# The first gate's sum over partitions: from TensorE's product with ones to one GpSimd instruction

## What was changed

GpSimd runs `partition_all_reduce` on the 128x512 partial sums as soon as they are complete, and writes the sum to all partitions of `gates[:, 1]`, which holds nothing else until the second gate is formed at the end. TensorE's product, ScalarE's copy, and the waits that kept the transposes off that bank are gone. VectorE's first two gate steps, at heads 23 and 24, read `gates[:, 1]` instead of `mod_acc[:, L_GA]`.

```diff
--- before.py
+++ after.py
@@ -155,7 +155,6 @@
         rms_bank, rk_bank = bank[3], bank[2]
         s_bank, t_bank, o_bank, sum_bank, v_bank = bank[0:2], bank[2:4], bank[4], bank[5], bank[6:8]
         o_last = bank[1]
-        gate_bank = t_bank[(GATE_STEP + 1) % 2]
         x1_bank = bank[6:8]
         h2_bank = bank[0:3] + bank[4:5]
         rank_bank, gate2_bank, mod2_bank = bank[0], bank[3], bank[5]
@@ -186,8 +185,8 @@
         s_mm, max_done, negmax_done, exp_done, inv_done, prob_ready = (
             sem("s_mm"), sem("max_done"), sem("negmax_done"), sem("exp_done"), sem("inv_done"), sem("prob_ready"))
         t_mm, pT_copied, pv_mm, o_ready, o_lo = sem("t_mm"), sem("pT_copied"), sem("pv_mm"), sem("o_ready"), sem("o_lo")
-        mod2_weighed, gate_mm, gate_copied, gate_sign, gate_size, gate_ready, mod2_mm, mod2_ready = (
-            sem("mod2_weighed"), sem("gate_mm"), sem("gate_copied"), sem("gate_sign"), sem("gate_size"), sem("gate_ready"), sem("mod2_mm"), sem("mod2_ready"))
+        mod2_weighed, gate_summed, gate_sign, gate_size, gate_ready, mod2_mm, mod2_ready = (
+            sem("mod2_weighed"), sem("gate_summed"), sem("gate_sign"), sem("gate_size"), sem("gate_ready"), sem("mod2_mm"), sem("mod2_ready"))
         bo_gated, x_bo_ready, gate2_mm = sem("bo_gated"), sem("x_bo_ready"), sem("gate2_mm")
         out_gated = sem("out_gated")
         rank_mm, rank_ready = sem("rank_mm"), sem("rank_ready")
@@ -311,6 +310,8 @@
             pool.wait_ge(const_ready, 2)
             nc.gpsimd.affine_select(out=ident[:], in_=ident[:], compare_op=ALU.not_equal, fill=1.0, base=0,
                                     pattern=[[-1, P]], channel_multiplier=1).then_inc(const_ready, 1)
+            pool.wait_ge(mod2_weighed, KT * (L_GA + 1))
+            nc.gpsimd.partition_all_reduce(gates[:, 1], mod_acc[:, L_GA], P, bass.bass_isa.ReduceOp.add).then_inc(gate_summed, 1)
 
         @block.scalar
         def _(act):
@@ -446,9 +447,6 @@
                     copy_pT(n + 1)
                 if n + AHEAD - 1 < H:
                     normalise(n + AHEAD - 1)
-                if n == GATE_STEP + 1:
-                    act.wait_ge(gate_mm, 1)
-                    nc.scalar.activation(mod_acc[:, L_GA], gate_bank[:, :], ACT.Copy).then_inc(gate_copied, 1)
                 if n + WV_SLOTS < CHUNKS:
                     hi_wv(n + WV_SLOTS)
                 if n + AHEAD < H:
@@ -681,11 +679,11 @@
 
             def gate_step(n):
                 if n == GATE_WORK[0]:
-                    dve.wait_ge(gate_copied, 1)
-                    sign_gate(gates[:, 0], mod_acc[:, L_GA]).then_inc(gate_sign, 1)
+                    dve.wait_ge(gate_summed, 1)
+                    sign_gate(gates[:, 0], gates[:, 1]).then_inc(gate_sign, 1)
                 if n == GATE_WORK[1]:
                     dve.wait_ge(gate_sign, 1)
-                    size_gate(mod_acc[:, L_GA], gates[:, 0], mod_acc[:, L_GA]).then_inc(gate_size, 1)
+                    size_gate(mod_acc[:, L_GA], gates[:, 0], gates[:, 1]).then_inc(gate_size, 1)
                 if n == GATE_WORK[2]:
                     dve.wait_ge(gate_size, 1)
                     join_gate(gates[:, 0], mod_acc[:, L_GA]).then_inc(gate_ready, 1)
@@ -889,8 +887,6 @@
             def transposes(n):
                 pe.wait_ge(prob_ready, n + 1)
                 after(pe, pT_copied, n - 1)
-                if n == GATE_STEP + 3:
-                    pe.wait_ge(gate_copied, 1)
                 for k in range(TT):
                     last = nc.tensor.transpose(t_bank[n % 2][:, k * P:(k + 1) * P], prob[n % PROBS][:, k * P:(k + 1) * P], ident[:])
                 last.then_inc(t_mm, 1)
@@ -930,11 +926,6 @@
                         last.then_inc(x1_mm, 1)
                 if n < H - 1:
                     last.then_inc(wo_mm, 1)
-
-            def sum_gate():
-                pe.wait_ge(mod2_weighed, KT * (L_GA + 1))
-                pe.wait_ge(pT_copied, GATE_STEP + 2)
-                mm(gate_bank[:, :], ones[:], mod_acc[:, L_GA], start=True, stop=True).then_inc(gate_mm, 1)
 
             def mod2_columns():
                 pe.wait_ge(mod2_weighed, 4 * KT)
@@ -996,8 +987,6 @@
                 weigh(n)
                 if n:
                     project(n - 1)
-                if n == GATE_STEP:
-                    sum_gate()
             add_part()
             project(H - 1)
```

## The program it belongs to

```python
mod = (_silu(c) @ wmod).reshape(4, 6, 1, 512)
sa, ca, ga, sb, cb, gb = (mod[:, i] for i in range(6))
ga = (2 * (ga >= 0) - 1) * jnp.maximum(jnp.abs(ga), 0.25)
gb = (2 * (gb >= 0) - 1) * jnp.maximum(jnp.abs(gb), 0.25)
h = _layernorm(x) * (1 + ca) + sa
x = x + ga * attention(h)       # 32 heads of 128, RMS norm on q and k, float32
h = _layernorm(x) * (1 + cb) + sb
x = x + gb * ffn_with_lora(h)
```

## Baseline

| | |
|---|---|
| Median of 3 runs | 217.13 us (216.29 to 217.35) |
| The profiled execution's own time | 216.63 us |
| Its span on the slowest core (core 5) | 214.8 us |
| Spans of the 8 cores | 211.6 to 214.8 us |
| TensorE busy | 206.6 us (96%) |
| VectorE busy | 158.7 us (74%) |
| ScalarE busy | 134.0 us (62%) |
| GpSimd busy | 0.9 us, 8 instructions |
| Chain that ended last | TensorE 90%, DMA 4%, VectorE 2%, ScalarE 1% |

### One profiled run, no edit

One profiled execution on the slowest core, in us unless ns is written; L12 is line 12 of the kernel. 1 busy time (PEld: TensorE's weight loads), 2 busy tenths in 40 slices (PEclk: granted clock), 3 DMA queues, 4 the chain that ended last, 5 costly groups with the idle time before them and its releaser, 6 DMA issues.

```text
span 214.8 us, 4101 instructions; the slowest of 8 cores (211.6 to 214.8 us)
## 1 busy us (share of the span) xinstructions
PE 206.6 (96%) x1346; PEld 185.9 (87%) x1346; DVE 158.7 (74%) x412; ACT 134.0 (62%) x313; POOL 0.9 (0%) x8
## 2 busy tenths in 40 slices
PE   6499999999999999999999999999999999999995
PEld 6499999999999999998878887888888888876874
DVE  1757657776839878966477988798898889875585
ACT  5013644464416545637698988989989899787430
POOL 1000000000000000000000000000000000000000
PEclk9859999999999999999999999999999999999999
DMA  5999499899998898039485879957968632233001
GB/s 167 282 289 321 145 301 317 262 253 316 223 316 254 238 334 313 3 64 250 180 276 153 187 184 252 292 178 226 294 175 234 247 99 66 85 98 98 3 0 49
DMA packets 17156, 43.08 MB, mean 200 GB/s; under 512 B 2160, under 2 KB 2672, under 8 KB 16496
## 3 DMA queue, kind: packets, MB, share of 16 engines
q1 hardware_dynamic: 16992, 42.82, 66.4%
q10 hardware_dynamic: 144, 0.00, 0.0%
HBM read 42.55 MB, written 0.26 MB: 199 GB/s over the span
## 4 chain that ended last, share of the span: by engine, by line
PE 90%; DMA 4%; DVE 2%; ACT 1%; issue 1%; SPq 0%; DVEq 0%; ACTq 0%
PE bank L871 21%; PE bank L816 20%; PE bank L811 13%; PE bank L915 8%; PE bank L905 7%; PE bank L887 6%; DMA wv_raw<-wmod_early 4%; PE bank L895 3%; PE bank L803 3%; PE bank L838 2%; PE bank L957 1%; PE bank L1013 1%; PE bank L928 1%; PE bank L921 1%; PE bank L827 1%
## 5 line engine op out<-in xcount | busy, mean ns | idle before, releaser
L871 PE MATMUL bank<-w_hi,hcat 128*128 128x512 f32 x128 | 45.1, 434 | 0.1
L816 PE MATMUL bank<-hcat,w_hi 128*128 128x256 f32 x240 | 44.8, 287 | 0.0
L816 PEld LDWEIGHTS bank<-hcat,w_hi 128*128 128x128 f32 x240 | 37.2, 191 | 0.0
L816 PE MATMUL bank<-hcat,w_lo 128*128 128x256 f32 x120 | 33.9, 283 | 0.0
L811 PE MATMUL bank<-h,w_raw 128*128 128x128 f32 x256 | 31.0, 275 | 0.0
L811 PEld LDWEIGHTS bank<-h,w_raw 128*128 128x128 f32 x256 | 30.0, 192 | 0.1
L871 PEld LDWEIGHTS bank<-w_hi,hcat 128*128 128x128 f32 x128 | 23.8, 189 | 4.8 <-issue 0.4
L871 PE MATMUL bank<-w_lo,hcat 128*128 128x512 f32 x64 | 25.3, 395 | 0.0
L407 ACT ACTIVATE work<-work,negmax,rms 128x256 f32<-128x256 f32 x32 | 19.2, 600 | 7.9 <-DVE negmax L649 7.6
L328 ACT ACTIVATE w_hi<-w_raw 128x1024 fp32r<-128x1024 f32 x14 | 14.7, 1058 | 14.4 <-issue 14.4
L816 PEld LDWEIGHTS bank<-hcat,w_lo 128*128 128x128 f32 x120 | 22.9, 191 | 0.0
(11 more groups left out here) (147 smaller groups left out, 336.5 us busy)
## 6 DMA issues: line engine op xcount, KB each, us to landing
w_raw<-wq SPq DMA_DIRECT2D x16, 512.0 KB, 6.1
wv_raw<-wv SPq DMA_DIRECT2D x32, 256.0 KB, 6.7
wo_raw<-wo SPq DMA_DIRECT2D x32, 256.0 KB, 3.8
w_raw<-wk SPq DMA_DIRECT2D x14, 512.0 KB, 6.4
w_raw<-wmod_late SPq DMA_DIRECT2D x4, 1024.0 KB, 7.2
wv_raw<-wmod_early SPq DMA_DIRECT2D x3, 512.0 KB, 9.1
w_raw<-wk SPq DMA_DIRECT2D x4, 256.0 KB, 12.4
w_raw<-w_ffn SPq DMA_DIRECT2D x1, 1024.0 KB, 7.4
```

The source lines that it names most:

```text
L816: last = mm(k_place(n), lhs[:, s, n % 2, k, :], hcat[:, k, rhs], start=k == 0 and i == 0, stop=k == KT - 1 and i == 2)
L871: last = mm(v_bank[t][:, :], hcat[:, k, lhs], rhs[:, s], start=k == 0 and i == 0, stop=k == KT - 1 and i == 2)
```

## Forecast, written ahead of the run

TensorE was taken to bound the kernel in the head loop, busy for all 10.00 us between 128 and 138 us. The sum was 217.13 - 0.85 = 216.3 us, stated as 216.4, range 215.7 to 229.

## On the chip

The edit cost 4.4% of the run time.

The kernel after takes 226.41 us (median of 4 runs, 225.91 to 228.29) beside 216.95 us of the kernel before: 1.0439 times as long, 95% interval 1.0397 to 1.0481, a loss of about 9.5 us. The profiled execution took 226.56 us; the spans of its cores are 219.9 to 224.8 us (median 223.2, before 212.6).

What follows compares the result with a forecast made beforehand.

Steps and rivals of the forecast that it cites:

- TensorE bounds the head loop and the product with ones is worth 0.85 us there: Head loop: TensorE is always busy, so dropping the product takes its head from 4.04 to 3.19 us, gaining 0.85 us.
- a fetch of the sum's code has 128 us in which to hide: Before the GpSimd sum, whose input is complete at 128.8 us: fetching its code has 128 us in which to hide.
- The rival, that the sum holds VectorE back: Head loop: GpSimd's sum holds VectorE's two-SBUF-input operations for its whole 12 us, giving about 227 us; slower had chance 0.45.
- the forecast's own sum, 217.13 - 0.85 us: Whole kernel: 217.13 us less 0.85 us for the dropped product gives 216.3 us, stated as 216.4.
- a sum longer than 53.5 us would stop VectorE: At VectorE's first gate read, 182.3 us: a sum outlasting the 53.5 us since its input was complete would stop VectorE.

## Afterwards

### Why the prediction was wrong

The forecast was 216.4 us, hardly changed, with 215.7 to 229 us as range and slower at 0.45; measured were 226.41 us beside 216.95 us. The time lies in the range, but the forecast itself was for a small gain and a large loss came. The main cause is at the start of the kernel: the affine selection, the GpSimd instruction that finishes the identity matrix, starts 11 to 14 us late, since the code of the new sum had displaced its own in the execution before. Step by step:

1. **That TensorE bounds the head loop and the product with ones is worth 0.85 us there: right.** A head without it takes 3.18 to 3.20 us, the one with it 4.04. With one code library and the sum on GpSimd in four short pieces, every head takes 3.17 to 3.20 us, and the spans of cores 0 to 3 are 0.95 us shorter than before (211.85 beside 212.8 us); with the full sum and the product side by side the head takes 0.83 us more than with the sum alone.

2. **That a fetch of the sum's code has 128 us in which to hide, and so costs nothing: this is the step that failed, and it is the main cause.** The sum's own code does have that time: its configuration instruction is issued at 14.9 us and the sum runs at 138 us, as soon as its input is complete. But its library takes the place of the one that the affine selection uses, and that selection, at the start of the kernel, makes the identity matrix. The kernel before finds the selection's library where the last execution left it, and starts the selection at 1.34 us (1.34 or 1.35 us on every core). The kernel after leaves the sum's library behind, so each execution has to bring the other one back first: the selection starts at 12.2 to 15.3 us (11.1 to 14.2 us of idle time on GpSimd in which no instruction is shown), TensorE's opening products and transposes wait for it, and the first key product starts 10.2 us later by the median of the cores. That is 10.2 of the 10.6 us by which the median of the spans grew. Runs show it from both sides, beside 215.43 us of the kernel before: with the first library loaded again at the very end of GpSimd's program the time is 216.60 us, 1.0053 of before instead of 1.0439, and with one library for everything 215.99 us, 1.0020; whereas the kernel before with nothing but a sum of a single column added, 0.40 us long, takes 224.60 us, 1.0430 of before. And with the kernel after changed so that TensorE's opening products do not read the identity, the time is 221.01 us, 3.9 us less than 1.0439 gives. Whether the weights that the DMA engines move during the selection's wait (share 0.92 between 10 and 15 us on core 6) stretch the wait was not tried.

3. **The rival, that the sum holds VectorE back, was right as a mechanism and far off in size.** It said that the sum would hold up VectorE's operations on two SBUF tiles for 12 us. It gave 227 us, close to the measured time, by luck: the loss came from elsewhere. No run shows a hold of 12 us: the length was the author's estimate, and that the hold lasts for all of it was assumed. The sum took 3.25 us. It held one operation of two SBUF tiles by 1.70 us (2.38 for 0.68), and TensorE stopped for 1.05 to 1.11 us. The head took 4.48 to 4.53 us without the product, 1.3 us more than an undisturbed one, a term that the forecast's own sum, 217.13 - 0.85 us, left out. So the middle of the kernel nets +0.45 us instead of -0.85: with only the start repaired the change is no gain, and with the sum in pieces as well it is the 0.95 us of the spans above. The hold on two SBUF inputs shows where the sum is long (2.38 us for 0.68), and not where it is 1.07 us long (0.68 us unchanged). That it spares operations with one SBUF input is not shown: one kept its 0.35 us, but it ran in the sum's first half microsecond. The held operation ended at 140.91 us, 0.46 us before the recorded end of the sum, though such ends are rough on GpSimd.

4. **That a sum longer than 53.5 us would stop VectorE: never came into question** at 3.25 us.

The range held the time only because this rival had stretched it. Its chance of 0.45 for slower stood on this rival alone: the start of the kernel, where the loss is, was not looked at, since the change touches nothing there.

### What to carry to other kernels

Before a new kind of GpSimd instruction goes into a kernel, list which code library each of its GpSimd instructions needs, and look at the first that has to wait for one (here the affine selection; GpSimd's memsets ahead of it ran by 1.09 us in the kernel after too). Every program here that ended with another library than it began with started the selection 10 to 14 us later than the kernel before. The price is what waits for it: 1.0439 times before in the kernel after and 1.0430 with the sum of one column, but 1.0245 where the opening products did not wait. Use one library that holds them all (1.0020 here), or load the first one again behind the last use (1.0053). And try a long GpSimd sum beside VectorE operations with two SBUF inputs in pieces: here one of 3.23 us stopped TensorE for 1.06 us, and four of 1.07 us stopped it in no head.

### What was not expected of the hardware

- In these runs GpSimd's code library outlives the execution: with the same pair of configuration instructions at 1.3 us, the affine selection starts at 1.34 us when the last execution ended with its library, and at 12.2 to 15.3 us when it did not (11.4 to 14.5 us with the sum of one column).
- The sum over 128 partitions of 128x512 values took 3.23 to 3.25 us, 128x128 values 1.07 us and 128x1 values 0.40 or 0.41 us.
- A sum of 3.25 us held the operation that began 0.40 us after its start by 1.70 us; in pieces of 1.07 us, one that began 0.44 us after the start of a piece was not held at all (0.68 us).
- With the opening products moved ahead of the identity, TensorE's granted clock stood at 0.50 from 15 to 20 us on the slowest core, where the engine had idled for 4.93 us before the transposes; whether the idling lowers it was not tried. In the kernel after, where the opening products run just ahead of them, it stayed at 1.00: eight transposes took 1.03 instead of 1.94 us. So part of what an earlier start of the opening products gave, 0.91 us on these eight transposes alone, was lost to the clock.
